# GpSimd's sends in two halves and a new VectorE order in the plain graph slots of a graph-attention and routed-expert kernel

## The edit

VectorE's list in a plain slot is put in another order: the two probability operations (`d_prob`) and the reciprocal of the softmax sums move, the low part of the second layer norm's transpose (`d_xlo`) and the softmax scaling go ahead of the elu's second half (`d_x2`), and the seven small dependent gate operations (`d_gate`) are interleaved with other work, for which the statistics of the first layer norm are cut into two pairs of tiles. GpSimd sends two tiles, computes both powers, takes 1 from `x`, sends the other two tiles, and numbers the tokens; before, it sent all four first. TensorE transposes the gate's columns ahead of the product `t_g`. No operation is added or taken away, and the other kinds of slots stay as they were.

```diff
--- before.py
+++ after.py
@@ -462,6 +462,16 @@
                         cout[:, q.ring, b, :], None,
                         bounds_check=TOKENS - 1, oob_is_err=False).then_inc(out_sent[q.two], 16)
 
+            def plain_slot(t):
+                send(t, (0, 1))
+                power(t, 4, "stats2", "var_eps2", ve2, lambda g: rowb[:, g.ring, :, RSTD],
+                      lambda g: rowb[:, g.ring, :, RSTD], "rstd2_ok", "xn_ok")
+                power(t, 0, "stats", "var_eps", ve, lambda g: mv[:, g.two, :, 1],
+                      lambda g: rstd[:, g.two], "rstd_ok", "fn_ok")
+                minus_one(t)
+                send(t, (2, 3))
+                number(t)
+
             def slot(t):
                 send(t, range(TPG))
                 send_out(t)
@@ -472,9 +482,10 @@
                 minus_one(t)
                 number(t)
 
-            for n in range(SLOTS):
-                t = Group(n)
-                slot(t)
+            for n in range(T0):
+                plain_slot(Group(n))
+            for n in range(T0, SLOTS):
+                slot(Group(n))
 
         @block.tensor
         def _(pe):
@@ -750,8 +761,8 @@
                 t_pT(t)
                 t_hid(t, (0,))
                 t_hid(t, (1,))
+                t_gate(t)
                 t_g(t)
-                t_gate(t)
                 t_hid(t, (2, 3))
                 t_hout(t)
                 t_rank(t)
@@ -969,15 +980,17 @@
             def x_ready(g):
                 dve.wait_ge(x_in[g.ring], 16 * (g.n // RING + 1))
 
-            def d_stats(t):
+            def d_stats(t, tiles=range(TPG)):
                 g = back(t, 0, NG)
                 if g is None:
                     return
-                x_ready(g)
-                after(dve, S["var_eps"], g, 2)
-                for b in range(TPG):
+                if tiles[0] == 0:
+                    x_ready(g)
+                    after(dve, S["var_eps"], g, 2)
+                for b in tiles:
                     m = V.bn_stats(bn[:, g.two, b, :], xb[:, g.ring, b, :])
-                m.then_inc(S["bn_ok"], 1)
+                if tiles[-1] == TPG - 1:
+                    m.then_inc(S["bn_ok"], 1)
 
             def d_aggr(t):
                 g = back(t, 0, NG)
@@ -1341,43 +1354,44 @@
                 d_norm2(t)
                 first_tiles(t, 6)
                 d_route(t, 0)
-                d_prob(t, 0)
                 d_route(t, 1)
                 d_norm(t)
                 first_tiles(t, 7)
                 d_route(t, 2)
-                d_prob(t, 1)
+                d_prob(t, 0)
                 d_elu(t)
                 first_tiles(t, 8)
+                d_prob(t, 1)
+                d_probs(t)
                 d_route(t, 3)
-                d_probs(t)
-                d_x2(t)
-                first_tiles(t, 0)
                 d_v(t)
                 d_probs_n(t)
+                first_tiles(t, 0)
+                d_xlo(t)
                 first_tiles(t, 1)
-                d_xlo(t)
-
+                d_x2(t)
                 d_f2(t)
                 first_tiles(t, 2)
                 d_stats2(t)
                 first_tiles(t, 3)
                 d_leaky(t)
+                d_gate(t, 0)
                 first_tiles(t, 4)
                 d_aggr2(t)
+                d_gate(t, 1)
                 if not filling:
-                    d_stats(t)
-                d_gate(t, 0)
+                    d_stats(t, (0, 1))
+                first_tiles(t, 5)
+                d_gate(t, 2)
+                if not filling:
+                    d_stats(t, (2, 3))
+                d_gate(t, 3)
+                d_max(t)
+                d_gate(t, 4)
                 if not filling:
                     d_aggr(t)
-                d_gate(t, 1)
-                d_max(t)
-                first_tiles(t, 5)
-                d_gate(t, 2)
+                d_gate(t, 5)
                 d_mask(t)
-                d_gate(t, 3)
-                d_gate(t, 4)
-                d_gate(t, 5)
                 d_gate(t, 6)
 
             def slot_both(t):
```

## The computation

```python
x = x + gnn(layernorm(x), adj)
x = x + ffn(layernorm(x))

def gnn(feat, adj):
    h = feat @ W
    logits = (h @ a_1).T + h @ a_2 + (h @ a_12) @ h.T
    e = where(adj > 0, leaky_relu(logits, 0.2), -9e15)
    h_prime = softmax(e) @ feat
    return elu(feat @ W_1 + h_prime @ W_2)

def ffn(x):
    H = gelu(x @ W1 + b1)                  # exact
    probs = softmax(H @ Wg + bg)
    e = argmax(probs)                      # one expert for each token
    return probs[e] * (H @ Wd[e] + bd[e])
```

## Where the time went without the edit

| | us |
|---|---|
| time, median of 3 | 668.69 (668.44 to 669.11) |
| the profiled execution's own time | 669.68 |
| its span | 667.9 |
| TensorE busy, 150 to 200 us (plain slots) | 48.14 of 50 |
| VectorE busy, same stretch | 49.01 of 50 |
| ScalarE busy, same stretch | 46.94 of 50 |
| GpSimd busy, same stretch | 34.76 of 50 |

### One profiled run, no edit

How to read it: one execution, slowest core, us unless ns; L and a number is a source line. 1 busy time by engine, 2 the same in 40 slices (tenths; PEclk the granted TensorE clock), 3 DMA queues, 4 the chain that set the end, 5 groups by cost and what they waited for, 6 DMA issues and landing times. The chain is left out here.

```text
span 667.9 us, 16009 instructions
## 1 busy us (share of the span) xinstructions
PE 604.0 (90%) x4174; PEld 497.0 (74%) x4174; DVE 509.0 (76%) x2154; ACT 463.9 (69%) x974; POOL 401.1 (60%) x551
## 2 busy tenths in 40 slices
PE   3889999999999999888999999988888999999990
PEld 2667777777777777676878888776677898999880
DVE  4589999999999999988888887765465556565540
ACT  1569999999999998787888777865643545444430
POOL 5123776767677676565476666666654565656563
PEclk9989999999999999989999999998899999999996
DMA  5441212222131212142222211121223232322210
GB/s 147 126 112 33 89 57 85 62 62 83 50 93 54 88 57 78 46 120 66 73 77 74 76 42 43 49 61 54 69 65 87 71 84 68 85 75 78 80 36 11
DMA packets 66346, 47.84 MB, mean 72 GB/s; under 512 B 9144, under 2 KB 60856, under 8 KB 66259
## 3 DMA queue, kind: packets, MB, share of 16 engines
q1 hardware_dynamic: 57778, 29.69, 17.1%
q0 software_dynamic: 8480, 17.13, 7.7%
HBM read 29.13 MB, written 18.17 MB: 71 GB/s over the span
## 5 line engine op out<-in xcount | busy, mean ns | idle before, releaser
L443 POOL DMA_INDIRECT rows<-rowb,desti x128 | 139.3, 1089 | 122.9 <-DVE desti L1192 93.7
L459 POOL DMA_INDIRECT out<-cout,ctok x136 | 134.4, 988 | 45.3 <-issue 45.3
L902 ACT ACTIVATE chT<-ps,b1f 128x512 f32<-128x512 f32 x136 | 91.2, 689 | 78.8 <-PE ps L592 77.8
L737 PE MATMUL ps<-wd,chT 128*128 x1088 | 129.0, 278 | 0.9 <-ACT chT L902 0.9
L737 PEld LDWEIGHTS ps<-wd,chT 128*128 128x128 f32 x1088 | 125.6, 194 | 2.9 <-issue 2.7
L875 ACT ACTIVATE hT<-ps,b1f 128x512 f32<-128x512 f32 x128 | 81.4, 691 | 0.4
L1326 DVE SCALAR_TENSOR_TENSOR cout<-ps,crow 128x128 f32<-128x128 f32 x136 | 38.3, 345 | 34.8 <-PE ps L737 34.8
L590 PE MATMUL ps<-cx_hi,w_hi 128*128 128x512 f32 x136 | 57.3, 421 | 0.3 <-ACT chT L902 0.3
L590 PE MATMUL ps<-xT_hi,w_hi 128*128 128x512 f32 x128 | 56.7, 443 | 1.1 <-ACT hT L875 0.8
L591 PE MATMUL ps<-cx_hi,w_lo 128*128 128x512 f32 x136 | 54.4, 400 | 0.0
L592 PE MATMUL ps<-cx_lo,w_hi 128*128 128x512 f32 x136 | 54.2, 398 | 0.0
(11 more groups left out here) (170 smaller groups left out, 1465.2 us busy)
## 6 DMA issues: line engine op xcount, KB each, us to landing
crow<-rows SPq DMA_DIRECT2D x136, 66.0 KB
xb<-x SPq DMA_DIRECT2D x32, 256.0 KB, 2.9
adjb<-adj SPq DMA_DIRECT2D x32, 256.0 KB, 3.3
out<-cout,ctok POOLq DMA_INDIRECT x136
rows<-rowb,desti POOLq DMA_INDIRECT x128
rows<-padrow SPq DMA_DIRECT2D x8, 66.0 KB, 1.6
bd<-L_ffn_bd SPq DMA_DIRECT2D x1, 512.0 KB, 5.5
w1f<-L_ffn_W SPq DMA_DIRECT2D x1, 256.0 KB, 3.7
```

Of the source, the lines that this page charges most:

```text
L443: nc.gpsimd.indirect_dma_start(rows[:, :], bass.IndirectOffsetOnAxis(desti[:, g.ring, b:b + 1], 0), rowb[:, g.ring, b, :], None, bounds_ch ...
L459: nc.gpsimd.indirect_dma_start(out_rows[:, :], bass.IndirectOffsetOnAxis(ctok[:, q.ring, b:b + 1], 0), cout[:, q.ring, b, :], None, bounds ...
L737: m = nc.tensor.matmul(bank(y_bank(q.n))[:, b, :], chT[:, q.two, h, b * P:(b + 1) * P], wd[:, bass.ds(experts[b] * (NCH * C) + h * C, C)], ...
L902: nc.scalar.activation(chT[:, q.two, h, :], ps[:, hid_bank(q.n, h), :], ACT.Gelu, bias=b1f[:, h:h + 1]).then_inc(C_["hid"], 1)
```

## Measured

The kernel now needs 4.6% more time.

The kernel with the change takes 699.5 us (median; 695.79 to 702.73) against 668.57 us (668.3 to 669.11) for the kernel before: 1.046 times the time, 95% interval 1.0389 to 1.0531. It is 31 us slower. Two of the four executions took about 696 us and two 702.7; the profiled one is of the first kind and has a span of 694.5 us, 26.6 more than before, and it is these 26.6 us that the trace can account for. TensorE's granted clock was 1.00 from 60 to 250 us in both kernels.

A forecast was written before the change was run, and what follows sets the result against it. Work on ScalarE and VectorE was to bound plain slots, saving 0.4 to 0.45 us in each of about 22: 9 to 10 us, less 2 us for new waits, leaving 7.5 us; forecast 661.2 us, range 654.5 to 669.5.

The forecast's parts named there:

- The loop from the sends through the power to xn is opened: Plain slots: two sends (some 2.5 us) leave the 11.59 us loop through VectorE and GpSimd; xn no longer awaits the power.
- What then binds is work, near 11.0 to 11.2 us a slot: Plain slots: ScalarE's floor near 11.0 us, VectorE's own list 11.1 to 11.2 us; gain 0.4 to 0.45 us a slot.
- for new waits: Whole kernel: an allowance of 2 us taken off the expected gain of 9 to 10 us, leaving 7.5 us.
- The way to the other side: Elu's second half waits for the last two sends: landing 2 us, loop about 12.0 us, kernel near 677 us; slower 0.16.
- The landing was read off a send with nothing beside it: Kernel before: the last send's data moved about 0.9 us after its instruction ended, completion later still; landing supposed 2 us.

## Review

### Why the prediction was wrong

The prediction was 661.2 us, 1.1% faster, and the kernel became 4.6% slower. The main cause: GpSimd's last two sends, now behind the powers, close a loop of 12.75 us through the landing of their data (from the end of the last send's instruction to the operation that waits for it). The elu's second half waits for this landing in each slot before it may write its row buffer again. With this wait alone taken away, by six row buffers in place of four and every order as changed, the kernel took 657.9 us, ratio 0.981 to the kernel before; with the wait it was 1.046.

- *The loop from the sends through the power to xn is opened.* Right: after the change the power ends 1.12 us before xn starts. But putting the four sends back to the front and keeping the new order of VectorE and TensorE (the weave) gave 658.8 us: that loop shrank from 11.59 to 11.07 us without the split of the sends, mostly because the first send took 1.10 us in place of 1.55. So opening it was worth only the rest, down to the 10.8 to 10.9 us that six buffers gave.
- *What then binds is work, near 11.0 to 11.2 us a slot.* This is the step that failed. The floor was sized well (10.8 to 10.9 us with six buffers, with VectorE busy 149.3 and ScalarE 149.2 of 150 us), but it isn't what binds. In the changed kernel VectorE is busy 125.4 of the same 150 us, where it was busy 146.5 before: a wait binds, of 24.2 us in 12 slots. The 2 us in all taken off "for new waits" stood in place of a sum over the new loop.
- *The way to the other side was the landing of the last two sends, with a loop of 12.0 us and a time of 677 us.* The mechanism was named right, and given too small a chance (0.16). Its sum had three terms too small. The landing, put at 2 us, took 2.57 us on average and in one slot 4.41. The rest of the loop, 10.0 us in that sum, took 10.33. And at the end 5.9 us more were lost in the two slots after the plain ones.
- *The landing was read off a send with nothing beside it.* In the kernel before, the last send's data had moved 0.9 us after its instruction. In the changed kernel the load of `x` is issued 0.9 us before the last send ends, and that of `adj` right behind it, 512 KB together. With the split of the sends alone, in VectorE's old order, the loads come 0.84 us after it; the landing took 1.41 us in most slots, the period of most slots was 11.77 us and the kernel 679.2 us (ratio 1.013). With the loads held back in the changed kernel it was 1.47 us. So the loads account for about 1 us of the landing, and the weave brings them there: it puts the softmax scaling and the low part between the elu's first half, which releases the load, and its second half, which waits for the sends. Holding the loads back didn't bring the time back (693.9 us, ratio 1.036), as the statistics in the same loop then waited for `x`.

Two halves of the change thus work against each other. The weave alone gave a ratio of 0.982, the split alone 1.013, and both together 1.046 instead of about 0.995 (the product). The weave's gain can't show while the loop through the landing binds, which even without the loads beside it would have about 11.7 us (an estimate: the 10.31 us of the changed kernel and the 1.41 us of the split alone), and the weave makes that loop longer still by moving the loads into the landing.

With the send alone on the DMA engines, the operation that waits for it starts 2.38 us (the split alone) and 2.44 us (the loads held back) after the start of the send's instruction. Of this 0.97 us are the instruction; the data moves within 0.2 us that begin some 0.55 us behind it, and about 0.7 us later the waiting operation starts. The Trainium skill, "DMA: Bandwidth & Descriptors", section "Anatomy of one DMA — SWDGE (gpsimd) path", states a nearly constant cost of about 2.0 us for a DMA issued by GpSimd, most of it in the confirmation of the write. The total here is somewhat above that, but the share differs: at most the 0.7 us after the data can be the confirmation. With the loads of the other queue beside it the same send took 3.41 us from its start. The same page, section "Issuing engines are not separate DMA queues", says that DMAs of all engines run on the same 16 DMA engines and interleave. The trace agrees: in one slot of the changed kernel the DMA engines have a share of 0.98 to 1.13 for 1.5 us while the late tiles are on their way, in place of the 0.41 behind the last send of the kernel before.

### What to carry to other kernels

When DMAs are moved later within a repeating stage, look first for the operation that waits for their landing, and sum the loop through it: data ready, issue, landing, first reader or writer, and back to the data. Take the landing from a moment with the traffic it will meet, and ask which loads the same reorder releases just then. A deeper ring on the buffer that is sent opens such a loop: here two more buffers turned 1.046 into 0.981. But leaving the sends where they were gave 0.982 with four buffers, so test the halves of a change apart before paying for buffers.

### What the runs showed of the hardware beyond that

GpSimd's subtraction on `x` (128x512, 0.62 to 0.67 us) makes a VectorE operation longer that starts while it runs. In the kernel before, in the slots from 100 to 180 us, the small product of the positions started 0.08 us after the subtraction and took 0.56 to 0.58 us, about up to the subtraction's end; in the changed kernel it starts with the subtraction or 0.05 us ahead of it and takes 0.18. There the four normalizations fn start up to 0.10 us after the subtraction and take 1.40 to 1.42 us together, against 1.10 to 1.11 before, where they start as it ends. With the split alone the subtraction runs well ahead of both, and they take 0.18 and 1.12 to 1.16 us. The Trainium skill, "GPSIMD Engine Reference", states in its table of specifications that GpSimd shares its way to the on-chip buffer with VectorE and that some VectorE instructions contend with it; these durations agree with it.

The reverse shows in the sends. Of all sends between 60 and 260 us in the six traces, 40 start with 0.3 to 0.65 us of VectorE's softmax scaling or of the elu's second half left, two operations that read two operands from the on-chip buffer; they take 1.21 to 1.56 us, on the whole longer the more is left. The 354 others take 0.97 to 1.14 us. No run moved one of these two operations alone.
